# A transformer tower with pairwise-difference attention: RoPE attention, expert layer and PSUM banks laid out anew

### What does this kernel compute?

```python
h = _rmsnorm(x, ln1_w)
q = (h @ wq.T)...; k = (h @ wk.T)...; v = (h @ wv.T)...      # 4 query heads, 2 key/value heads of 16
q = q * cos + _rotate_half(q) * sin
k = k * cos + _rotate_half(k) * sin
scores = einsum('bhtd,bhsd->bhts', q, repeat(k)) / sqrt(16)    # causal mask, then softmax -> att
x = x + einsum('bhts,bhsd->bhtd', att, v) @ wo.T
flat = _rmsnorm(x, ln2_w)
probs = softmax(flat @ router_w.T); top-2 of 8 experts, renormalised -> weights
for e in range(8):
    out += weights[:, e] * ((silu(flat @ w1[e].T) * (flat @ w3[e].T)) @ w2[e].T)   # hidden size 170
return x + out
```

### Which lines change?

- PSUM: `pA`, `pQ` and the four `pF` become `pY` (two banks, for the front and RoPE attention) and three `pH` banks (for the experts). `ORDER` is written anew; RoPE attention of a group now stands between the expert tiles of the group before, and some expert work is two groups back (`-2`).
- RoPE: q and its rotated twin are projected into one set of partitions (32 rows for a head), multiplied once by a table that holds cosine and sine, and never added: for q the score matmul sums the halves, for k a matmul with `twin` does, and ScalarE copies its result to `ke`.
- Values: the probabilities now move through TensorE and the values are the weights, so y comes out transposed; the denominators are a second set of matmuls with ones.
- Experts: float32 weights `wh` (w1 in rows 0 to 63, w3 in rows 64 to 127) replace the pairs of float16 parts; the input is float32, written into both halves of the rows.
- Routing: top-2 works on shifted logits with 17 steps, placed one by one between other work of VectorE.
- The maxima and their rounds keep their split among engines.

```diff
@@ ORDER, tensor and scalar @@
-        "f_v-1 f_q-1 f_k-1 rnd.4:a rnd.5:a rnd.6:a rnd.7:a rnd.8:a rnd.0:b rnd.1:b front_mm:a+1 f_sc.0-1 "
...
+        "f_turn.0-1 soft_pv:a f_turn.1-1 f_h.5-2 rnd.2:b front_norm:a+1 f_val.0-1 f_h.6-2 rnd.3:b rnd.4:b "
+        "f_h.7-2 rnd.5:b f_val.1-1 f_h.8-2 front_mm:a+1 rnd.6:b f_h.9-2 f_sc.2-1 f_h.10-2 rnd.7:b rnd.8:b "
+        "f_sc.3-1 f_e.0-2 f_e.1-2 soft_pt:b f_turn.2-1 soft_pv:b f_turn.3-1 f_e.2-2 f_val.2-1 f_val.3-1 "
...
+        "soft_e:a+1 f_exp.0 f_exp.1 soft_pt:a+1 f_h.4-1 f_turn.0 rl.2:b+1 f_h.5-1 rl.3:b+1 f_turn.1 f_h.6-1 "
+        "rl.4:b+1 front_norm:a+2 f_h.7-1 rl.5:b+1 f_h.8-1 rl.6:b+1 front_mm:a+2 f_h.9-1 rl.7:b+1 f_h.10-1 "
+        "front_split:a+2 f_exp.2 soft_m:b+1 rl.0:a+2 soft_e:b+1 f_exp.3 soft_pt:b+1 f_turn.2 rl.1:a+2 "
@@ PSUM @@
-        pA = ps("pA", [P, 512])
-        pQ = ps("pQ", [P, 512])
-        pF = [ps(f"pF{s}", [P, 512]) for s in range(4)]
+        pY = ps("pY", [P, 1024])
+        pH = [ps(f"pH{s}", [P, 512]) for s in range(3)]
...
+        def heads(n):
+            return half_y((n + 1) % 2)
+
+        def one(n):
+            return pH[(1 + 2 * n) % 3]
+
+        def three(n):
+            return pH[(2 + 2 * n) % 3]
@@ tensor @@
-                elif part == "f_q":
-                    project(0, pF[3])
+                elif part == "f_qk":
...
+                    for m in range(2):
+                        for b in range(2):
+                            rows = slice(C * b, C * b + C)
+                            last = nc.tensor.matmul(half_y(b)[:, 256 * m:256 * m + 256], ropew[rows, 2 * m, b, :],
+                                                    fxT[rows, :, :], start=True, stop=True)
+                    last.then_inc(S["f_proj"], 1)
+                elif part == "f_kk":
...
+                    nc.tensor.matmul(half_y(0), twin[:], rk[:].rearrange("p n t -> p (n t)"),
+                                     start=True, stop=True).then_inc(S["f_kk"], 1)
...
-                    for h in range(NH):
-                        last = nc.tensor.matmul(pF[n][:, KW * h:KW * h + KW], fpT[n][:, h, :],
-                                                vf[:, n, h * NKV // NH, :], start=True, stop=True)
+                    for at in range(2):
+                        for h in range(NH):
+                            values = ones32[:, 0:HP] if at else vf[:, n, h * NKV // NH, :]
+                            last = nc.tensor.matmul(heads(n)[HP * h:HP * h + HP, T * at:T * at + T], values,
+                                                    fpT[n % 2][:, h, :], start=True, stop=True, skip_group_check=True)
...
-                    one, three = pF[2 * (n % 2)], pF[2 * (n % 2) + 1]
+                    if n == 0:
+                        pe.wait_ge(S["f_xsT"], g + 1)
+                        before(pe, "f_oe", g, 4)
+                    else:
+                        nth(pe, "f_sg", g, NT, n)
...
-                    nc.tensor.matmul(one[:], w1h[:, n, :], xsT[:], start=True, stop=False)
-                    nc.tensor.matmul(one[:], w1l[:, n, :], xsT[:], start=False, stop=True)
...
-                    nc.tensor.matmul(three[:], w3h[:, n, :], xsT[:], start=True, stop=False)
-                    nc.tensor.matmul(three[:], w3l[:, n, :], xsT[:], start=False, stop=True).then_inc(S["f_h13"], 1)
+                    nc.tensor.matmul(one(n)[:], wh[0:C, P * n:P * n + P], xsT[0:C, :], start=True, stop=True)
+                    nc.tensor.matmul(three(n)[:], wh[C:P, P * n:P * n + P], xsT[C:P, :],
+                                     start=True, stop=True).then_inc(S["f_h13"], 1)
@@ scalar @@
+                elif part == "f_ke":
+                    act.wait_ge(S["f_kk"], g + 1)
+                    for h in range(NH):
+                        rows = slice(HP * h, HP * h + HP)
+                        last = nc.scalar.activation(ke[rows, :, h, :], half_y(0)[rows, :].rearrange(
+                            "p (n t) -> p n t", n=4), ACT.Copy)
+                    last.then_inc(S["f_ke"], 1)
@@ gpsimd @@
-                    for h in range(2, NH):
-                        rows = slice(HP * h, HP * h + HP)
-                        last = nc.gpsimd.tensor_tensor(ke[rows, :, h, :], r3[rows], r4[rows], ALU.add)
@@ vector @@
-                    rotate(pF[3], pF[2], r1, r2).then_inc(S["f_qrope"], 1)
...
-                    nc.vector.tensor_tensor(qe[:], r1[:], r2[:], ALU.add).then_inc(S["f_qe"], 1)
...
-                    rotate(pF[0], pF[1], r3, r4).then_inc(S["f_krope"], 1)
...
-                        last = nc.vector.tensor_tensor(ke[rows, :, h, :], r3[rows], r4[rows], ALU.add)
...
+                    rotate(qe, 0, csq).then_inc(S["f_qe"], 1)
...
+                    rotate(rk, 1, cs).then_inc(S["f_rk"], 1)
...
-                    nc.vector.tensor_scalar(fnm[n][:], fmx[n][:], -HD ** -0.5, None, ALU.mult).then_inc(S["f_nm"], 1)
...
-                    nc.vector.tensor_copy(xs[:, :, 0, :], xf[:]).then_inc(S["f_xf"], 1)
...
-                    nc.vector.tensor_tensor(xs[:, :, 1, :], xf[:], xs[:, :, 0, :], ALU.subtract).then_inc(S["f_xs"], 1)
```

More of the change, by code:

```diff
@@ L215, in tower @@
         fxT = sb("fxT", [P, 2, T])
-        vf = sb("vf", [P, 4, NKV, KW])
-        r1, r2 = sb("r1", [P, 4, T]), sb("r2", [P, 4, T])
-        r3, r4 = sb("r3", [P, 4, T]), sb("r4", [P, 4, T])
+        vf = sb("vf", [P, 4, NKV, HP])
         qe = sb("qe", [P, 4, T])
+        rk = sb("rk", [P, 4, T])
         ke = sb("ke", [P, 4, NH, T])
-        fmx = [sb(f"fmx{s}", [P, NH]) for s in range(4)]
         fnm = [sb(f"fnm{s}", [P, NH]) for s in range(4)]
[L223 to L227, removed]
+        fp = [sb(f"fp{s}", [P, NH, T]) for s in range(2)]
+        fpT = [sb(f"fpT{s}", [P, NH, T]) for s in range(2)]
+        frd = [sb(f"frd{s}", [P, T]) for s in range(2)]
+        yT = sb("yT", [P, 4, T])
         x2 = sb("x2", [P, 4, C])
         ms = sb("ms", [P, 4])
[L230 to L234, removed]
+        sq2 = sb("sq2", [P, 4, C])
+        xsT = sb("xsT", [P, 4 * T])
+        lg = {n: sb("lg_" + n, [P, 4, NE]) for n in ("a", "e", "c", "s1", "a2", "eq", "d", "s2", "sel", "tp", "wt")}
+        l1 = {n: sb("l1_" + n, [P, 4]) for n in ("mx", "c1", "m2", "c2", "st", "z", "de", "rd")}
         sg = [sb(f"sg{s}", [P, 512]) for s in range(2)]
@@ L323, in bank, with front, half_y, mixed @@
             return pT[:, 512 * s:512 * s + 512]
+        def front(p, s):
+            return half_y(p) if isinstance(p, int) and p < 2 else bank(s)
+        def half_y(n):
+            return pY[:, 512 * n:512 * n + 512]
+        def heads(n):
[4 more added lines that the diff above has]
+            return pH[(2 + 2 * n) % 3]
+        def mixed(n):
+            return pH[(2 * NT + 1 + n) % 3]
         def halves(x):
@@ L361, in _ @@
             sp.dma_start(H[:], kh).then_inc(S["ld_h"], 16)
-            sp.dma_start(w13raw[:, 0:2 * NT * P], w13).then_inc(S["ld_w13"], 16)
+            for b in range(2):
+                rows = slice(C * b, C * b + C)
+                sp.dma_start(wh[rows, :], w13[rows, NT * P * b:NT * P * b + NT * P]).then_inc(S["ld_w13"], 16)
+            for h in range(NH):
+                for i, name in enumerate(("cos", "sin")):
+                    sp.dma_start(cs[HP * h + HD * i:HP * h + HD * i + HD, :],
+                                 kf[HP * h:HP * h + HD, KCOL[name][0]:KCOL[name][1]]).then_inc(S["ld_cs"], 16)
+            sp.wait_ge(S["w_wo"], 1)
+            for h in range(NH):
+                sp.dma_start(wo32[HP * h:HP * h + HD, :],
+                             wts[HD * h:HD * h + HD, WCOL["wo"][0]:WCOL["wo"][0] + C]).then_inc(S["ld_wo"], 16)
             def chunk(i):
@@ L448, in _ @@
             pe.wait_ge(S["w_ones"], 1)
-            nc.tensor.matmul(pF[2][:, 0:128], ones32[:], wdiag[:], start=True, stop=True).then_inc(S["w_row"], 1)
+            nc.tensor.matmul(pH[2][:, 0:128], ones32[:], wdiag[:], start=True, stop=True).then_inc(S["w_row"], 1)
             tr(0)
@@ L465, in _ @@
             ropew = w("rope").rearrange("p (m b o) -> p m b o", m=4, b=2)
[L467 to L471, removed]
             def do(part, p, s, g, n):
@@ L475, in do @@
                     pe.wait_ge(S["a_xn"], p + 1)
-                    before(pe, "a_v", p, 1)
-                    nc.tensor.transpose(pA[:, 384:512], xn[:].rearrange("p b c -> p (b c)"),
+                    if isinstance(p, int) and p < 2:
+                        pe.wait_ge(S["z_hT"], 6)
+                    before(pe, "dve_value", p, 2, 2)
+                    nc.tensor.transpose(front(p, s)[:, 384:512], xn[:].rearrange("p b c -> p (b c)"),
                                         k("ident")).then_inc(S["a_tr"], 1)
@@ L480, in do @@
                     pe.wait_ge(S["a_xT"], p + 1)
[L481 to L484, removed]
+                    z = front(p, s)
+                    nc.tensor.matmul(z[:, 0:128], w("qk")[:, 0:128], xT[:], start=True, stop=True)
```

(123 more changed lines are left out.)

194 lines of the change are left out of this document (71 added, 123 removed), and 30 rows, old and new, of the table ORDER.

### What did one profiled run look like?

How to read it: one execution, slowest core, us unless ns; L and a number is a source line. 1 busy time by engine, 2 the same in 40 slices (tenths; PEclk the granted TensorE clock), 3 DMA queues, 4 the chain that set the end, 5 groups by cost and what they waited for, 6 DMA issues and landing times.

```text
span 1168.5 us, 21469 instructions
## 1 busy us (share of the span) xinstructions
PE 969.9 (83%) x6714; PEld 613.2 (52%) x6714; DVE 923.8 (79%) x1917; ACT 716.0 (61%) x2117; POOL 758.9 (65%) x932
## 2 busy tenths in 40 slices
PE   4456988888898888889898888998888988898867
PEld 3313636565655636465554636565554636565634
DVE  5878787878879787978879797888879787876644
ACT  3356775848385775848476775748486774846332
POOL 5488847668584957667484857668494847756221
PEclk9756789898979999897989999798989989897969
DMA  3200000000000000000000000000000000000000
GB/s 124 64 25 6 3 8 4 10 3 11 2 11 2 2 11 2 9 2 11 2 7 7 2 11 2 9 2 11 2 5 8 2 9 1 10 1 10 5 1 6
DMA packets 22714, 12.43 MB, mean 11 GB/s; under 512 B 9704, under 2 KB 22272, under 8 KB 22424
## 3 DMA queue, kind: packets, MB, share of 16 engines
q1 hardware_dynamic: 22680, 12.01, 3.6%
HBM read 7.81 MB, written 4.19 MB: 10 GB/s over the span
## 4 chain that ended last, share of the span: by engine, by line
PE 43%; DVE 24%; ACT 18%; issue 11%; POOL 3%; DMA 0%; DVEq 0%; ACTq 0%; SPq 0%; POOLq 0%
DVE ring L1049 8%; PE pT L509 6%; PE pF L620 5%; PE pF L470 5%; PE pT L516 5%; PE pF L572 5%; ACT ring L733 5%; DVE hh L1151 4%; PE pF L560 3%; ACT fp L762 3%; ACT sg L792 3%; PE pT L529 2%; PE pF L584 2%; POOL ring L836 2%; ACT L792 2%
## 5 line engine op out<-in xcount | busy, mean ns | idle before, releaser
L836 POOL TENSOR_SCALAR ring<-pk 128x128 f32<-128x128 f32 x512 | 411.9, 820 | 9.6 <-PE pT L509 4.0
L1049 DVE TENSOR_TENSOR ring<-pk 128x2048 f32<-128x2048 f32 x160 | 369.5, 2321 | 7.8 <-ACT pk L723 6.7
L733 ACT ACTIVATE ring<-qk 128x128 f32<-128x128 f32 x1024 | 320.1, 408 | 55.6 <-PE pT L516 55.6
L620 PE MATMUL pF<-W,hh 128*128 128x128 f32 x1408 | 168.9, 278 | 22.9 <-DVE oe L1156 12.3
L620 PEld LDWEIGHTS pF<-W,hh 128*128 128x128 f32 x1408 | 160.5, 192 | 32.2 <-DVE oe L1156 18.7
L792 ACT ACTIVATE sg<-pF 128x512 f32<-128x512 f32 x176 | 103.4, 596 | 61.2 <-PE pF L612 58.7
L509 PE MATMUL pT<-ring,sg 128*32 128x512 f16 x1536 | 126.7, 454 | 10.0 <-DVE ring L1049 5.9
L1151 DVE TENSOR_TENSOR hh<-sg,pF 128x512 f32<-128x512 f32 x176 | 117.0, 683 | 19.2 <-ACT sg L792 18.9
L877 POOL TENSOR_TENSOR o<-oe 128x512 f32<-128x512 f32 x32 | 68.2, 2132 | 88.3 <-DVE oe L1156 88.3
L753 ACT ACTIVATE fxT<-pF 128x256 f32<-128x256 f32 x16 | 6.1, 384 | 181.2 <-PE pF L536 181.2
L572 PE MATMUL pF<-vf,r 128*128 128x17 f32 x512 | 85.2, 307 | 12.2 <-ACT r L767 12.1
(11 more groups left out here) (187 smaller groups left out, 1724.5 us busy)
## 6 DMA issues: line engine op xcount, KB each, us to landing
h_scratch<-ring SPq DMA_DIRECT2D x8, 256.0 KB, 2.5
hin<-h_scratch SPq DMA_DIRECT2D x32, 64.0 KB, 1.8
h<-h_scratch SPq DMA_DIRECT2D x32, 64.0 KB, 1.8
out<-fo SPq DMA_DIRECT2D x16, 128.0 KB, 1.9
W<-wts SPq DMA_DIRECT2D x1, 1508.0 KB, 8.5
hh<-w SPq DMA_DIRECT2D x1, 1408.0 KB, 11.4
K<-kf SPq DMA_DIRECT2D x1, 276.0 KB, 2.8
W<-wts SPq DMA_DIRECT2D x1, 124.0 KB, 2.7
```

The source lines that it names most:

```text
L620: last = nc.tensor.matmul(pF[n % 2][:, C * e0:C * e0 + 2 * C], hh[:, t, 128 * n:128 * n + 128], w("w2")[:, P * t:P * t + P], start=t == 0, ...
L733: ins = nc.scalar.activation(ring[:, 4 * r + j, T * i:T * i + T], qk[s][:, T:2 * T], ACT.Relu, bias=qk[s][:, q:q + 1], scale=-1.0)
L836: ins = nc.gpsimd.tensor_scalar(ring[:, 4 * r + j, T * i:T * i + T], pk[s][:, T:2 * T], ABOVE, pk[s][:, q:q + 1], ALU.min, ALU.max)
L1049: nc.vector.tensor_tensor(ring[:, 4 * r:4 * r + 4, :].rearrange("p j (i t) -> p j i t", i=4), pk[s][:, 0:T].rearrange("p (i j v) -> p v j ...
```

### How fast was the old version?

| what | value |
|---|---|
| time, median of three runs | 1165.87 us |
| profiled execution: own time / span of the profile | 1170.24 us / 1168.5 us |
| busy, whole span: PE / DVE / ACT / POOL | 969.9 / 923.8 / 716.0 / 758.9 us |
| busy in the 70 us from 440 to 510 us: PE / DVE / ACT / POOL | 60.22 / 59.87 / 43.31 / 47.61 us |
| chain that ended last, by engine | PE 43%, DVE 24%, ACT 18%, issue 11%, POOL 3% |
| largest wait of ACT (for the group's transposed input) | 181.2 us in 16 waits |

### Faster or slower?

Change in run time: -3.4%.

The kernel takes 1125.64 us (median of four runs, 1123.63 to 1127.30) where the kernel before took 1165.12 us in its four runs of the same comparison: a ratio of 0.9656, with a 95% interval from 0.963 to 0.9681, or 39.5 us less. The profiled execution took 1126.27 us, with a span of 1124.4 us.

What follows compares the result with a forecast made beforehand. Neither TensorE nor VectorE alone was taken to set the period; hand-overs through shared PSUM banks did too. A 5.4 us shorter period over 15 periods saves 81 us, tail unchanged: 1166 - 81, about 1085 us, range 1010 to 1175.

Steps and rivals of the forecast that it cites:

- The forecast was 60.5 us: Period of one group between input copies: expected near 60.5 us, 5.4 us less, 81 us over 15 periods.
- no waiting of RoPE attention for expert banks: RoPE attention was to stop waiting for PSUM banks used by the experts; no separate size given.
- 5 us of VectorE: VectorE per group: fewer products and sums save 3.6 us, other cuts about 2.4, larger divisions return 0.8; some 5 less.
- 3 us of TensorE: TensorE per group: projections and values save about 3 us, while an expert tile stays near 0.9 us.
- the tail as before: Time behind the last group's input copy: expected to stay as in the kernel before, 63.8 us.
- "0.8 us" back: Division on VectorE: larger divisions were to give back 0.8 us of the savings in each group.
- the forecast 0.9: Expert tile on TensorE: if the two float32 row halves overlap, a tile stays near 0.9 us.
- the strongest way to the other side: Row halves not overlapping: 0.8 us more per tile, 11 tiles, period about 68 us, time near 1200; slower overall 0.18.
- Two more table loads for a group: ScalarE: exponentials in two places between the Silus add two table loads of 1.28 us each.
- idle time would take them up: ScalarE's long idle time was to absorb four key copies, estimated 2.6 us, and two table loads of 1.28 us.

### Why was the prediction right, and where it was not?

The main cause of the measured outcome: the period of a group fell from 65.94 to 59.89 us, 90.8 us over 15 periods, and the time behind the last group's input grew from 63.8 to 113.2 us, which took 49.4 us back. The period fell by less work and, as far as a subtraction shows, by expert tiles that fill the waits of the attention; the tail grew by a group of experts left open and by a missing bank.

- *The period.* The forecast was 60.5 us, and 59.89 was measured. Its reasons, some work less and no waiting of RoPE attention for expert banks, point the right way; that the size came out so near is partly luck, since the 5.4 us were not added up from the terms (5 us of VectorE, 3 us of TensorE, the waits without a price). With less work of VectorE, GpSimd and TensorE, but the order and banks of before, the period was 62.07 us; so less work is worth some 3.9 of the 6.05 us, and by subtraction some 2.2 are left to the order and banks, in which tiles of one group fill the waits in another group's attention. Two waits speak for that. ScalarE waited 181.2 us for the group's transposed input before and waits 11.3 us now. And with tiles 5 to 10 and the expert sums moved out of the attention, and with four banks for the experts, ScalarE waited 226.0 us for the maxima of the scores (1.1 with them in it), and the period was 72.4 us where 57.9 was measured with them in it. How much of the 2.2 us is the order's and how much a higher granted clock's (0.91 before, 0.94 after, in the periods) stays open.
- *The tail.* This is the step that failed: "the tail as before". It was argued from the operations alone, and the two causes are in the order and the banks. In the lists the copy of a group's input stands ahead of all expert tiles of the group before, so at the last copy a whole group of experts is still to come: the stretch from there to the last group's sum of attention and input took 54.25 us, against 27.6 before, and 25.4 with the changed operations in an order that leaves no group open. And three banks make each tile wait for the Silu of the tile before: without other work beside it that is a ladder of 2.78 us a tile, on which the clock stayed at its lower level, and the last group's experts took 58.95 us against 36.2. With a fourth bank for the experts and nothing else the kernel took 1077.22 us, 48.4 less: the tail fell by 19.5 us, the period by 2.0. With it the last group's experts still took 46.8 us; why these 10.6 us over the kernel before stay was not tested.
- *VectorE.* Forecast 5 us less for a group; busy time fell from 811.28 / 15 = 54.1 to 761.96 / 15 = 50.8 us, by 3.3. The mis-sized term is the division: "0.8 us" back, where four reciprocals of 128 columns at 946 ns in place of four of 4 columns at 173 ns alone are 3.1 us. It weighs little: 2.7 us of VectorE for each group, taken out of the kernel before together with the sums of GpSimd, shortened its period by only 1.3 us.
- *TensorE.* Forecast 3 us less; busy time fell from 865.84 / 15 = 57.7 to 815.13 / 15 = 54.3, by 3.4. The row halves do overlap: a tile takes 1.06 us, a little above the forecast 0.9. So the strongest way to the other side, row halves one after the other, did not happen. It was priced too low by its own rows: two products of 1.10 us are 1.3 us above the 0.9 of a tile, not 0.8, some 14 us over 11 tiles; and 9 us more with 3 less would have made a period of 72 us, not 68.
- *ScalarE.* Two more table loads for a group (31 before, 63 after, in 16 groups) and 2.3 us of key copies came as forecast. That idle time would take them up was right for this order only: in the order of before, with key copies set ahead of the pair's input and other work left out, the kernel took 1194.16 us, 2% more than before.

The total was forecast at 1085 us and came out at 1125.64, inside the range: the tail took 49.4 us that the forecast did not have, and the periods gave some 10 us more than it had.

### What carries over to other kernels?

A pipeline with one more stage in flight can buy a shorter period and pays at the end, where nothing fills its waits (here 26.7 us for the group left open, 22.8 for the last group's experts): count the work still open when the last input arrives, and price it without company. A buffer that nearly suffices beside other work turns into a ladder when it stands alone; before a change is judged by its order of work, look whether a free bank takes that wait away. Busy time taken off an engine is worth what the order lets through: here 4.6 us of TensorE gave 2.6, and 2.7 us of VectorE with 2.5 us of GpSimd's sums gave 1.3.

### What did the runs show of the hardware?

- VectorE's reciprocal costs by the column: 173 ns for 4, 946 ns for 128, thus (946 - 173) / 124 = 6.2 ns a column, while a product of 128 columns takes 291 ns. The Trainium skill says in "VectorE: DVE Perf Modes", section "First, the fixed hardware budget", that the reciprocal is an iterative division with a repeat count of 8; the trace does not show the iteration, but its price: a product costs (683 - 291) / 384 = 1.0 ns a column, a sixth.
- TensorE's granted clock fell where TensorE waited, and on the ladder it did not rise again. After 4.87 us without a matmul it was 0.50 (the lower level, 1.2 GHz), and through the ladder, with TensorE busy 22.3 of 31.0 us, it stayed there. In the kernel before it was 0.50 at the same place and 0.96 over the tiles, with TensorE busy 10.3 of 12.0 us. The same pass took 1.06 us at the lower level and 0.59 us in the steady part. With the fourth bank the clock over the last group's experts was 0.78 instead of 0.62; how much of that kernel's shorter tail is the clock's was not taken apart.
- The same 512 maxima of 128 columns on GpSimd were recorded at 820 ns each before, at 563 to 728 in three kernels with less work on VectorE and GpSimd, and at 856 in the changed kernel. A saving of busy time on GpSimd is therefore not all work taken away; what sets the length was not tested.
